# Constant products on TensorE ahead of the first scores of two batches

## The chip, the cores and the metric

The kernel runs on one core of one Trainium2 chip. The metric is the device time of one launch in microseconds (us), less is better. It stands in float32 outside and uses float32, a 32-bit format for multiplication called fp32r here, and bfloat16 inside.

## The reference

The input x has 16 batch entries of 256 tokens by 256 features, and each entry has a condition vector of 64 numbers. Four layers follow one another, each steered by the condition:

```python
x = x + alpha * attention(gamma * rmsnorm(x) + beta)      # 16 heads of 16 features, softmax over 256 keys
x = x + f_alpha * swiglu(gamma_f * rmsnorm(x) + beta_f)   # hidden width 1024
x = x + int8_quantised(val * gelu(gate)) @ ternary(down_w).T
x = x + relu(x @ (Wd + dWd).T + bd) @ (Wu + dWu).T + bu   # dWd, dWu are products of the condition
out = (layernorm(x) * w + b + tanh(cond @ lin_w.T + lin_b)) * w + b
```

Only the softmax of the first layer matters for the change. The kernel takes the maximum of each row of scores off before the exponential.

## The kernel before

**A pipeline over batch entries.** The work is cut by batch entry (called batch from here). One call of `run(a, f, g, nxt)` on each engine does a stage: the attention of batch `a`, the feed-forward layer and the quantised layer's first part of batch `f` (one entry behind), the rest of batch `g` (two behind), and the first norm and projections of `nxt`. The stage of batch 0 has no `f` and no `g`, the stage of batch 1 has no `g`; from batch 2 on all are there, and 12 of the stages are one loop. `starts(b)` is true for batch 0 alone. So `starts(a)` means the first stage, and `starts(f)` the second one. Each engine has its own list of instructions, and semaphores order them across engines; on one engine the order is the written one.

**What TensorE does around the change.** In a stage, TensorE first runs ten steps with the gate and output products of `f` (L652, L666) and the sixteen products `max_scores` of `a` (L593), from which VectorE takes row maxima (L1306). Step 7 ends with `max_turn` (L599), which transposes the maxima. ScalarE copies them to `max_rows` (L997), and two transfers on the sync engine's queue (L400) put them as a row into `q_stack`. In the meantime TensorE does the norm product of `nxt` (`norm_a`, L553) and, in the first two stages only, products called `hyper_product` (L756) that make the adapters' weights. After that come `scores(a, 0)` to `scores(a, 2)` (L611), whose first one waits for both the copy and the transfers:

```python
if h == 0:
    pe.wait_ge(max_dma.sem, max_dma.at(b))
    pe.wait_ge(max_row.sem, max_row.at(b))
if h >= 3 and h != 6:
    pe.wait_ge(s_exp.sem, s_exp.at(b, h - (2 if h < 6 else 3)))
```

Each head's score is turned by ScalarE into probabilities (`exps`, L1005), and the scores from head 3 on wait for those exponentials. In the second stage `norm_g(f)` (L676) stands between the scores of heads 4 and 5, and waits for a square on ScalarE (L958). Then `attend` (L621) multiplies four heads' probabilities with the values, and three more such turns follow, with hyper products between them in the first stage after every turn and in the second after turns 2 and 3.

**What ScalarE does in that place.** In the first stage its list is: the guess of the next norm (L962, L964), the copy of hyper product 3 (L1104) with its store, the issue of two loads of weights (`raw_load`, L1112), and then the exponentials. In the second stage it is: the copy of hyper product 12, a table load (L1142), the guess, the copy of hyper product 13 and its store (L1104, L286), and then the exponentials, with the square after the second one.

**The bank.** PSUM bank 2 holds in turn the value projection, every third of the `max_scores` products, and from `attend` on the outputs of turns 0 and 1. `max_turn` has waited for all sixteen reductions, so between it and `attend` nothing is read from bank 2 in the first two stages, and `attend` starts its sums anew.

Of the kernel before, what the change touches and what calls it, by code (L numbers as in the profile page):

```python
# [23 lines left out]
NB, T, D = 16, 256, 256  # L24
# [54 lines left out]
def build(nc, xT, condT, w_cond, w_qkvT, w_oT, w_ghT, w_outT, out_b, w_upT, w_downT,  # L79
          w_hyper, head_rows, adapt_w, adapt_b, bd, bu, ln_w, ln_b, lin_b, ident_in, out):  # L80
    with ExitStack() as ctx:
        def sb(name, shape, dt=F32, stack=ctx):
            return stack.enter_context(nc.sbuf_tensor(name, shape, dt))
# [4 lines left out]
        bank = [ctx.enter_context(nc.psum_tensor(f"bank{i}", [P, 512], F32)) for i in range(8)]  # L88

        def halves(i):  # L90
            return bank[i][:].rearrange("p (a n) -> p a n", a=2)
# [9 lines left out]
        w_qkv = sb("w_qkv", [P, DC, 3 * D])  # L101
# [20 lines left out]
        mean_w = sb("mean_w", [P, P])  # L122
# [176 lines left out]
        def maxima(c):  # L299

            return range(0, 3) if c == 0 else range(2 * c + 1, 2 * c + 3)
# [4 lines left out]
        def starts(b):  # L306

            return b is not None and not b.follows()

        with nc.Block() as block:  # L310
# [239 lines left out]
            def _(pe):  # L550
                def mean(at, src):
                    for c in range(DC):
                        mm = pe.matmul(at, mean_w[:], src[:, c, :], start=(c == 0), stop=(c == DC - 1))  # L553
                    return mm
# [25 lines left out]
                def max_scores(b, n):  # L580
                    pair, qt = n // 2, n % 2
                    if n == 0:
                        pe.wait_ge(stack_dma.sem, stack_dma.at(b))

                    if n == 0:
                        pe.wait_ge(qk_lo.sem, qk_lo.at(b, 1))
                    if n == 1:
                        pe.wait_ge(qk_lo.sem, qk_lo.at(b, 2))
                    if n == 2:
                        pe.wait_ge(v_ready.sem, v_ready.at(b))  # L590
                    if n >= 3:
                        pe.wait_ge(max_red.sem, max_red.at(b, n - 2))
                    pe.matmul(bank[n % 3][:], q_stack[:, pair, qt * P:(qt + 1) * P],  # L593
                              k_stack[:, 2 * pair:2 * pair + 2, :], start=True, stop=True).then_inc(max_mm.sem, 1)
# [46 lines left out]
                def gate(b, c):  # L641
                    if c == 0:
                        pe.wait_ge(n2_dve.sem, n2_dve.at(b))
                        pe.wait_ge(n2_hi.sem, n2_hi.at(b))
                    if c >= 2:
                        pe.wait_ge(g_dve.sem, g_dve.at(b, c - 1))
                    at = halves(4 + c % 2)
                    for x in range(2):
                        n = 0
                        for w, h in ((gh_hi, h2_hi), (gh_lo, h2_hi), (gh_hi, h2_lo)):  # L650
                            for d in range(DC):
                                mm = pe.matmul(at[:, x, :], w[:, d, x * F + c * P:x * F + (c + 1) * P], h[:, d, :],  # L652
                                               start=(n == 0), stop=(n == 5))
                                n += 1
                    mm.then_inc(g_mm.sem, 1)
# [44 lines left out]
                def q_turn(b, t):  # L700
                    pe.wait_ge(q_dve.sem, q_dve.at(b, 7 * t + 7))
                    at = bank[7 - t][:].bitcast(BF16).rearrange("p (c n) -> p c n", n=P)
                    if t == 1:
                        pe.wait_ge(u_dve.sem, u_dve.at(b))
                    for c in range(FC):
                        mm = pe.transpose(at[:, c, :], q_int[:, c * P:(c + 1) * P], ident_bf[:])
                    mm.then_inc(qT_mm.sem, 1)

                def mlp_down(b, t):
                    pe.wait_ge(u_dve.sem, u_dve.at(b))  # L710
                    pe.wait_ge(qT_dve.sem, qT_dve.at(b))
                    for c in range(FC):
                        mm = pe.matmul(halves(7)[:, t, :], q_T[:, t, c, :], down[:, c, :], start=(c == 0), stop=(c == FC - 1))  # L713
                    mm.then_inc(d_mm.sem, 1)
# [25 lines left out]
                def ln_var(b):  # L740
                    pe.wait_ge(n4_act.sem, n4_act.at(b, 1))
                    mean(bank[6][:, 0:T], sq4).then_inc(n4_pe.sem, 1)

                def by_act(n):
                    return n if n < HYPER_DVE[0] else n - len(HYPER_DVE)

# [14 lines left out]
                def run(a, f, g, nxt):  # L761
                    if starts(f):
                        pe.wait_ge(abs_mm.sem, 1)
                        pe.wait_ge(ternary.sem, TERNARY)
                        pe.wait_ge(cond_out.sem, 16)
                        pe.wait_ge(w_hi.sem, 2)
                        pe.wait_ge(w_lo.sem, 8)
                        pe.wait_ge(small_in.sem, 16 * 6)

                    for c in range(FC + 2):  # L770
                        if f and c < FC:
                            gate(f, c)
                        if g and c == 1:
                            q_turn(g, 0)
                        if g and c == 6:
                            q_turn(g, 1)
                        if a and c < FC - 1:
                            for n in maxima(c):
                                max_scores(a, n)
                        if a and c == FC - 1:  # L780
                            if starts(a):
                                pe.wait_ge(small_in.sem, 16 * 6)
                            max_turn(a)
                        if nxt and c == FC:
                            if f:
                                pe.wait_ge(g_dve.sem, g_dve.at(f, 7))
                            norm_a(nxt)
                        if f and c >= 2:
                            ffn_out(f, c - 2)
                        if a and c == FC - 2:  # L790
                            max_scores(a, 15)
                        if starts(a) and c in (7, 9):
                            hyper_product(c // 2 - 1)
                        if starts(f) and c in RUN1:
                            hyper_product(8 + RUN1.index(c))
                    if g:
                        mlp_down(g, 0)
                    if a:
                        for h in range(0, 3):
                            scores(a, h)  # L800
                    if g:
                        mlp_down(g, 1)
                    if a:
                        for h in range(3, 5):
                            scores(a, h)
                    if f:
                        norm_g(f)
                    for t in range(4):
                        if a:
                            if t == 2 and f:  # L810
                                pe.wait_ge(n3_dve.sem, n3_dve.at(f))
                            if t == 0:
                                for h in range(5, 8):
                                    scores(a, h, nxt)
                            elif t == 3 and nxt:
                                project_v(nxt, 0)
                            attend(a, t)
                        if starts(a):
                            hyper_product(4 + t)
                        if starts(f) and t >= 2:  # L820
                            hyper_product(12 + t)
                        if g and t < 3:
                            (y_turn, adapter_down, adapter_up)[t](g)
                        if a and t < 2:
                            for h in range(4 * t + 8, 4 * t + 12):
                                scores(a, h)

                    if nxt:
                        project_qk(nxt)
                    if g:  # L830
                        ln_mean(g)
                    if a:
                        if starts(a):
                            pe.wait_ge(wo_in.sem, 16)
                        project(a)
                    if g:
                        ln_var(g)
                    if nxt and not a:
                        project_v(nxt, 0)
                    if a:  # L840
                        norm_f(a)
                    if nxt:
                        project_v(nxt, 1)
                    if f:
                        for n in range(8):
                            up(f, n)
# [935 lines left out]
```

## Time and profile before

| what | value |
|---|---|
| time, median of 3 runs | 1051.48 us (1051.34 to 1051.81) |
| time of the profiled execution | 1048.74 us |
| its span, first to last instruction | 1046.9 us |
| mean granted TensorE clock | 0.967 of full speed |
| TensorE matmul busy | 979.8 us, 94% of the span |
| VectorE busy | 751.2 us, 72% |
| ScalarE busy | 554.0 us, 53% |
| GpSimd busy | 192.0 us, 18% |

The span leaves out what lies around the first and last instruction, 1048.74 - 1046.9 = 1.8 us. PE is TensorE's matmul side, PEld its weight loads, DVE VectorE, ACT ScalarE, POOL GpSimd, and SP the sync engine; a q behind an engine's name is its own issuing side. A clock of 0.50 is 1.2 GHz and 1.00 is 2.4 GHz. A float32 product of the program shows as two matmul entries in the profile, an fp32r product as one.

### The profile page before, as it was taken

Reading aid. Unit: us, or ns where it says so; the run is one execution under the profiler, and the core shown is the slowest. Engines: PE = TensorE matmul, PEld = TensorE weight load, DVE = VectorE, ACT = ScalarE, POOL = GpSimd, SP = SyncE. Lnnn points to the kernel's source line nnn. Section 1 sums busy time; section 2 is a strip of 40 time slices with the busy share of each in tenths; the row PEclk is TensorE's granted clock in tenths of the full one; section 3 lists DMA queues with packets and bytes.
Section 4 is the critical chain, followed back from the end, with each engine's and each line's share of the span. In section 5 each row is a group of like instructions: output and inputs, shape, how many; then the busy total and the mean of one; then the engine's idle time right before and its main releaser. Section 6 shows DMA issues by size and latency. Waiting matters only on the chain.

```text
span 1046.9 us, 20910 instructions
## 1 busy us (share of the span) xinstructions
PE 979.8 (94%) x6674; PEld 801.0 (77%) x6674; DVE 751.2 (72%) x1720; ACT 554.0 (53%) x1166; POOL 192.0 (18%) x246
## 2 busy tenths in 40 slices
PE   5585989999999999999999999999999999998995
PEld 4243758888797978888897979788887979786783
DVE  3736467777787878787777778787777878786646
ACT  2163364655546474656555473746555464736442
POOL 1411331112020201111020201121120202011220
PEclk9577999999999999999999999999999999999998
DMA  8994533040302213040403112040404022130000
GB/s 273 280 366 146 202 147 107 2 143 2 120 22 83 59 41 101 1 141 1 141 1 109 33 60 81 21 121 1 141 1 130 12 82 60 41 92 2 21 21 11
DMA packets 78320, 89.43 MB, mean 85 GB/s; under 512 B 18688, under 2 KB 64912, under 8 KB 75664
## 3 DMA queue, kind: packets, MB, share of 16 engines
q1 hardware_dynamic: 72640, 63.86, 20.5%
q0 software_dynamic: 2304, 16.78, 4.3%
q10 hardware_dynamic: 3344, 8.39, 2.3%
q8 instruction: 18, 0.29, 0.1%
q14 instruction: 14, 0.11, 0.0%
HBM read 63.14 MB, written 25.31 MB: 84 GB/s over the span
## 4 chain that ended last, share of the span: by engine, by line
PE 72%; issue 10%; DVE 8%; DMA 5%; ACT 2%; SPq 2%; POOL 1%; DVEq 0%; ACTq 0%; POOLq 0%
PE bank L652 15%; PE bank L696 12%; PE bank L666 8%; PE bank L611 6%; PE bank L621 6%; PE bank L593 5%; PE bank L567 5%; PE bank L553 3%; PE bank L713 2%; PE bank L576 2%; PE bank L676 1%; PE bank L733 1%; PE bank L727 1%; DVE probs L1297 1%; DMA par_a<-cond_dram 1%
## 5 line engine op out<-in xcount | busy, mean ns | idle before, releaser
L1306 DVE TENSOR_REDUCE neg_max<-bank 128x2 f32<-128x512 f32 x256 | 162.1, 684 | 0.9 <-PE bank L593 0.9
L495 POOL TENSOR_TENSOR act_lo<-act_f,act_hi 128x256 fp32r<-128x256 f32 x120 | 89.4, 750 | 392.6 <-ACT act_hi L1048 392.6
L1005 ACT ACTIVATE probs<-bank 128x512 f32<-128x512 f32 x256 | 139.7, 598 | 25.7 <-PE bank L611 21.0
L1042 ACT ACTIVATE silu_g<-bank 128x256 f32<-128x256 f32 x128 | 49.2, 385 | 193.3 <-PE bank L652 193.2
L1084 ACT ACTIVATE gelu_g<-bank,r 128x256 f32<-128x256 f32 x128 | 60.9, 476 | 93.7 <-PE bank L696 92.0
L652 PE MATMUL bank<-h_hi,gh_hi 128*128 128x256 f32 x512 | 103.9, 285 | 4.6 <-DVE h_lo L1369 4.6
L652 PE MATMUL bank<-h_lo,gh_hi 128*128 128x256 f32 x512 | 103.5, 284 | 0.0
L652 PE MATMUL bank<-h_hi,gh_lo 128*128 128x256 f32 x512 | 103.3, 283 | 0.0
L1375 DVE TENSOR_TENSOR act_f<-bank,silu_g 128x256 f32<-128x256 f32 x128 | 53.8, 421 | 63.4 <-ACT silu_g L1042 63.4
L593 PE MATMUL bank<-k_stack,q_stack 128*128 128x512 f32 x256 | 87.8, 430 | 7.8 <-DMA k_stack<-k_dram 6.5
L652 PEld LDWEIGHTS bank<-h_hi,gh_hi 128*128 128x128 f32 x512 | 83.3, 190 | 13.1 <-issue 8.3
L696 PE MATMUL bank<-up_hi,h_hi 128*128 128x512 f32 x256 | 86.4, 419 | 2.0 <-DVE y L1279 1.2
L611 PE MATMUL bank<-q_stack,k_stack 128*128 128x256 f32 x512 | 84.6, 304 | 3.3 <-ACT probs L1005 2.3
L1413 DVE TENSOR_TENSOR act_u<-bank,gelu_g 128x256 f32<-128x256 f32 x128 | 54.1, 422 | 46.3 <-ACT gelu_g L1084 43.1
L472 POOL TENSOR_TENSOR xc<-xc,y 128x512 f32<-128x512 f32 x15 | 19.3, 1289 | 347.6 <-DVE y L1279 347.6
L696 PE MATMUL bank<-up_hi,h_lo 128*128 128x512 f32 x256 | 80.0, 394 | 0.0
L696 PE MATMUL bank<-up_lo,h_hi 128*128 128x512 f32 x256 | 80.0, 393 | 0.0
L652 PEld LDWEIGHTS bank<-h_hi,gh_lo 128*128 128x128 f32 x512 | 79.5, 191 | 0.0
L652 PEld LDWEIGHTS bank<-h_lo,gh_hi 128*128 128x128 f32 x512 | 79.4, 190 | 0.0
L611 PEld LDWEIGHTS bank<-q_stack,k_stack 128*128 128x128 f32 x512 | 69.2, 195 | 11.2 <-ACT probs L1005 5.1
L666 PE MATMUL bank<-act_hi,fo_hi 128*128 128x256 f32 x256 | 75.5, 295 | 0.9 <-POOL act_lo L495 0.7
L666 PE MATMUL bank<-act_hi,fo_lo 128*128 128x256 f32 x256 | 71.5, 279 | 0.0
(190 smaller groups left out, 2048.2 us busy)
## 6 DMA issues: line engine op xcount, KB each, us to landing
hyper<-w_hyper POOLq DMA_DIRECT2D x16, 1024.0 KB, 7.4
q_stack<-q_dram SPq DMA_DIRECT2D x96, 128.0 KB
k_stack<-k_dram SPq DMA_DIRECT2D x96, 128.0 KB
q_dram<-probs SPq DMA_DIRECT2D x16, 512.0 KB, 2.8
k_dram<-probs SPq DMA_DIRECT2D x16, 512.0 KB, 3.6
x_res<-xT SPq DMA_DIRECT2D x16, 256.0 KB, 2.8
x_in<-xT SPq DMA_DIRECT2D x15, 256.0 KB, 2.8
out<-xc SPq DMA_DIRECT2D x15, 256.0 KB, 2.5
```

What stands on the lines that cost most here:

```text
L495: pool.tensor_tensor(act_lo[:, c % 3, :], act_f[:, c % 2, :], act_hi[:, c % 3, :].bitcast(F32), ALU.subtract).then_inc(g_lo.sem, 1)
L593: pe.matmul(bank[n % 3][:], q_stack[:, pair, qt * P:(qt + 1) * P], k_stack[:, 2 * pair:2 * pair + 2, :], start=True, stop=True).then_inc(m ...
L611: mm = pe.matmul(halves(SCORE_BANKS[h])[:, k, :], k_stack[:, h, k * P:(k + 1) * P], q_stack[:, h // 2, :], start=True, stop=True)
L621: mm = pe.matmul(at[32 * j:32 * j + 32, t % 2, :], v_aug[:, k, 4 * t + j, :], probs[:, (4 * t + j) % SLOTS, k, :], start=(k == 0), stop=(k ...
L652: mm = pe.matmul(at[:, x, :], w[:, d, x * F + c * P:x * F + (c + 1) * P], h[:, d, :], start=(n == 0), stop=(n == 5))
L666: mm = pe.matmul(halves(3)[:, m, :], w[:, c, m * P:(m + 1) * P], h[:, c % 3, :], start=(c == 0 and m == 0 and n == 0), stop=(c == FC - 1 a ...
L696: mm = pe.matmul(halves(7 - n % 2), h[:, d, t * P:(t + 1) * P], both, start=(i == 0), stop=(i == 5))
L1005: act.activation(probs[:, h % SLOTS], halves(SCORE_BANKS[h]), ACT.Exp, scale=float(H / D) ** 0.5).then_inc(s_exp.sem, 1)
L1084: act.activation(gelu_g[:, n % 2, :], halves(7 - n % 2)[:, 1, :], ACT.Gelu, scale=r3[:, t:t + 1])\
L1306: dve.tensor_reduce(neg_max[:, qt, :, pair:pair + 1].rearrange("p a o -> p (a o)"), halves(n % 3), AX_X, ALU.max, negate=True).then_inc(ma ...
L1375: dve.tensor_tensor(act_f[:, c % 2, :], halves(4 + c % 2)[:, 1, :], silu_g[:, c % 2, :], ALU.mult)\
L1413: dve.tensor_tensor(act_u[:, t, c * UW:(c + 1) * UW], halves(7 - n % 2)[:, 0, :], gelu_g[:, n % 2, :], ALU.mult).then_inc(u_dve.sem, 1)
```

## The change

A function `keep_busy(n)` is added on TensorE. It issues n float32 products of the constant matrix `mean_w` (128x128) with 256 columns of the weights `w_qkv`, into the first half of bank 2. Nothing reads what they write, and they neither wait for a semaphore nor signal one. Three are issued in the first stage and six in the second, each time right ahead of the scores of head 0. Nothing is removed.

```diff
+                def keep_busy(n):
+
+                    for _ in range(n):
+                        pe.matmul(bank[2][:, 0:T], mean_w[:], w_qkv[:, 0, 0:T], start=True, stop=True)
+
 ...
                     if g:
                         mlp_down(g, 0)
+                    if starts(a):
+                        keep_busy(3)
+                    if starts(f):
+                        keep_busy(6)
                     if a:
                         for h in range(0, 3):
                             scores(a, h)
```

## Rows read from the trace of the kernel before

**Rows 1.** The page: TensorE's total, its clock in 40 slices, the last chain's shares.
```profile
PE 979.8 (94%) x6674; PEld 801.0 (77%) x6674; DVE 751.2 (72%) x1720; ACT 554.0 (53%) x1166; POOL 192.0 (18%) x246
...
PEclk9577999999999999999999999999999999999998
...
PE 72%; issue 10%; DVE 8%; DMA 5%; ACT 2%; SPq 2%; POOL 1%; DVEq 0%; ACTq 0%; POOLq 0%
```

**Rows 2.** Busy time in chosen stretches (columns in the first line).
```profile
core 0: us, PE busy (x) PEld busy (x) DVE busy (x) ACT busy (x) POOL busy (x), PEclk, DMA share, GB/s
57.10:61.75 4.65, 3.94 (x12) 1.38 (x12) 0.85 (x2) 3.07 (x5) 0.00 (x0) 0.50 0.96 363
61.75:62.69 0.94, 0.01 (x1) 0.01 (x1) 0.87 (x3) 0.60 (x1) 0.53 (x1) 0.50 0.02 8
62.69:66.40 3.71, 3.48 (x14) 3.18 (x15) 1.00 (x3) 2.48 (x6) 0.00 (x0) 0.50 0.77 237
133.98:136.08 2.10, 0.01 (x2) 0.01 (x1) 1.47 (x4) 1.60 (x5) 2.08 (x4) 1.00 0.21 20
97.80:107.30 9.50, 8.49 (x33) 5.78 (x34) 2.31 (x4) 1.31 (x3) 0.00 (x0) 0.50 0.49 146
```

**Rows 3.** The same view, three stretches of 1 us in which the clock changes.
```profile
66.00:67.00 1.00, 1.00 (x10) 0.84 (x13) 0.00 (x0) 1.00 (x3) 0.00 (x0) 0.81 1.05 438
138.00:139.00 1.00, 1.00 (x7) 1.00 (x7) 1.00 (x1) 0.74 (x3) 1.00 (x2) 0.53 1.02 426
141.00:142.00 1.00, 1.00 (x11) 0.64 (x6) 0.86 (x5) 0.44 (x1) 0.00 (x0) 0.76 1.00 426
```

**Rows 4.** Timeline of TensorE, first stage (start, duration, instruction, idle before it).
```profile
57.80 2.07 PE L553 MATMUL bank<-h,mean_w 128*128 128x256 f32 x4 [2.30 <-ACT h L958]
59.81 1.94 PE L756 MATMUL bank<-hyper,cond_t 128*32 128x512 f32 x8
62.69 1.65 PE L611 MATMUL bank<-q_stack,k_stack 128*128 128x256 f32 x6 [0.94 <-DMA q_stack<-few_rows]
64.57 2.32 PE L611 MATMUL bank<-q_stack,k_stack 128*128 128x256 f32 x10 [0.23 <-ACT probs L1005]
66.82 1.07 PE L621 MATMUL bank<-probs,v_aug 128*32 128x256 f32 x16
```

**Rows 5.** Timeline of ScalarE over the same stretch.
```profile
62.81 1.01 ACTq L1112 DMA_DIRECT2D w_raw<-w_upT  x2
63.92 3.55 ACT L1005 ACTIVATE probs<-bank 128x512 f32<-128x512 f32 x7 [1.51 <-PE bank L611]
68.02 0.60 ACT L1005 ACTIVATE probs<-bank 128x512 f32<-128x512 f32 x1 [0.55 <-PE bank L621]
```

**Rows 6.** Timelines of TensorE and ScalarE, second stage.
```profile
132.01 1.06 PE L756 MATMUL bank<-hyper,cond_t 128*32 128x512 f32 x8
133.00 0.98 PE L611 MATMUL bank<-q_stack,k_stack 128*128 128x256 f32 x6
...
134.99 0.34 ACTq L286 DMA_DIRECT2D delta_dram<-hyper_s  x1
135.43 1.09 ACT L1005 ACTIVATE probs<-bank 128x512 f32<-128x512 f32 x2 [0.47 <-ACT hyper_s L1104]
```

**Rows 7.** The chain that ended last, second stage (start, duration, piece).
```profile
136.08 0.99 PE bank L611 x4
...
137.08 1.05 PE bank L676 x8
138.14 1.43 PE bank L611 x6
139.57 1.87 PE bank L621 x16
141.44 1.28 PE bank L611 x8
```

**Rows 8.** Timeline of TensorE, float32 products of 128x256 at either clock.
```profile
87.01 3.58 PE L629 MATMUL bank<-o_norm,w_o 128*128 128x256 f32 x8 [5.38 <-DVE o_norm L1343]
...
149.77 3.72 PE L567 MATMUL bank<-h,w_qkv 128*128 128x256 f32 x16
```

**Rows 9.** The chain that ended last, early in the second stage.
```profile
101.71 1.65 PE bank L593 x3
103.36 1.87 PE bank L756 x8
105.22 2.58 PE bank L652 x12
```

## The prediction

> **What bounds the kernel now.** I read the page first. TensorE is busy 94% of the span, the last chain runs through it for 72% of the span, and its clock is well below full speed only in three of the first four of the forty slices, up to 105 us [rows 1]. The change acts in two places of the first two stages, at 62 and at 133 us, and a gain or a loss made there is handed on to the end by a TensorE that is busy in nine tenths of nearly every later slice. Then I read the busy time and the granted clock stretch by stretch around the two places [rows 2, 3], next the timelines of TensorE and ScalarE there, to see who waits for whom [rows 4 to 6], and the chain of the last end through the second place [rows 7]. The reader is to see three things. In the first stage TensorE waits 0.94 us for the row of maxima, all of it at half clock, and is granted the full clock only at about 66.4. In the second stage it doesn't wait for the row at all: the scores of heads 0 to 2 start at 133.00, on the heels of the hyper product. It idles 2.10 us afterwards, from 133.98 to 136.08, because ScalarE has its own queue to work off before the first exponential, and about 2 us behind this idle time the clock falls.
>
> **The change, part by part.** Nothing is taken away and nothing else is moved. Nine products are added to TensorE's list, with no transfer and no wait. What can change is when the scores start and what clock TensorE has.
>
> *What one product costs.* It is float32, 128x256, two entries. At full clock, eight of them took 3.72 us, 0.465 us each [rows 8]. At half clock two took 2.07 us with their end, 1.03 each [rows 4], and four took 3.58 us, 0.90 each [rows 8]. I take 0.465 and 0.90 us; 1.03 is the upper bound.
>
> *First stage, three products.* They can start when the hyper product is through, at about 61.7 [rows 4]. All at half clock they end at 61.7 + 2.7 = 64.4 (64.8 by the upper price), 1.7 us behind the 62.69 at which the scores start now. All at full clock they end at 63.1. Which it is depends on when the clock rises. In the trace it rose at 66.38 (the slice from 66 to 67 has a mean of 0.81, so 0.38 us of it at half) [rows 3], 3.7 us after work resumed at 62.69, and in that stretch TensorE was busy 3.48 of 3.71 us; before the gap it had been busy 3.94 of 4.65 us without a rise [rows 2]. With the gap filled TensorE works without a stop from 57.80 on. The same 3.7 us counted from there give 61.5 as the early case, and the end of the products, 64.4, as the late one. I take the middle, 63.0: 1.3 us at half clock are 1.45 products, the other 1.55 take 0.7 us, and the scores start at 63.7, 1.0 us late. But ScalarE issues two loads until 63.82 and starts the exponentials at 63.92 [rows 5], although the first scores, begun at 62.69, were long there. The first pair of scores at full clock takes about 0.4 us, so the exponentials start at 64.1, 0.2 us late. They come every 3.55/7 = 0.51 us, and the scores of head 7 wait for the fourth: it ends at 64.1 + 4 x 0.51 + 0.1 = 66.2, and `attend` can start at 66.5 where it started at 66.82, since the ten scores that took 2.32 us at half clock are no longer the limit [rows 4]. ScalarE's eighth exponential, which waited 0.55 us for `attend` [rows 5], moves by as much. Gain of the first stage: 0.3 us. Its ends: a rise at 64.4 puts the exponentials at 64.4 + 0.5 = 64.9, 1.0 us late, of which the faster scores give 0.5 back, a loss of 0.5; a rise at 61.5 leaves the exponentials at 63.92 and gains 0.5. If the clock did not rise sooner at all, the loss would be the whole 1.0.
>
> *Is it handed on?* From `attend` to the end of the stage TensorE, VectorE and ScalarE take turns with nothing from outside in the chain, and the k stack's transfers hang on that chain too; I count it in full.
>
> *Second stage, six products.* At full clock they take 6 x 0.465 = 2.8 us, from 133.0 to 135.8 [rows 6]. The scores of heads 0 to 2, which were covered, now follow them: the first pair is there at 135.8 + 0.4 = 136.2. ScalarE would have been ready at 135.43 (it came from a store issued at 134.99) [rows 6], so the exponentials start 0.8 us late. That is a sure cost, and what is queued behind it is the fourth score at 136.9 in place of 136.08. What may come back is the clock. It fell at 138.06 (mean 0.53 in that slice) and rose at 141.48 (mean 0.76) [rows 3]. What TensorE did before the fall was 2.10 us of nothing [rows 2], two heads of scores, and then 1.05 us of one-column products [rows 7]. The six products and the scores fill the gap up to about 136.8, and I expect no fall. The chain of the stage then reads: 0.99 us for the two heads, which ScalarE paces and which stay; 1.05 for L676; 0.98 in place of 1.43 for six scores, the price of the same six at 133.00 [rows 6]; 1.07 or less in place of 1.87 for `attend` [rows 4, 7]; 1.2 in place of 1.28 for the next eight scores. That is 0.45 + 0.80 + 0.1 = 1.35 us saved against 0.8 lost, a gain of 0.55 us. The ends: 0.8 us lost when the clock would not have fallen anyway or falls all the same; 1.35 us saved with a delay of 0.5, a gain of 0.85, when ScalarE's queue catches up.
>
> The Trainium skill's page TensorE: Matmul & The Clock Gate, section Why this matters for your kernels, warns only of idle gaps longer than either of these two. By that advice the clock would need no filler here, and the nine products would be cost alone, 1.8 us by the sums above, where the rows with the fall at 138.06 give a gain. The trace of before disagrees for the second place, where a gap of 2.10 us and little work behind it came before a fall.
>
> *Sum.* 0.3 + 0.55 = 0.85 us less, rounded to 0.9. The profiled execution took 1048.74 us (span 1046.9 and 1.8 around it) and would come to 1047.8 (span 1046.0). The median of the three runs is 2.7 us above the profiled execution; I take the same 0.9 off it: 1050.6 us.
>
> **The rivals.**
> *Cost alone.* The clock in the two places does not follow the filled gaps: it rises no sooner in the first and, in the timed runs, is at full speed in the second with or without the products. Then the first scores and with them the exponentials are 1.0 us late in the first stage and 0.8 us in the second: slower by 1.8 us, 1053.3 us. For it speaks that after 97.80 TensorE was busy 8.49 of 9.50 us and the clock stayed at half all the while [rows 2], so work with small gaps doesn't raise it at once, and that the median run is not the profiled one. Against it speaks that the work is without any gap from 57.80 on. It decides when the rise in the first stage comes later than about 64: from there the exponentials wait for more than the scores give back.
>
> *Nothing.* The two places cancel, one gaining what the other loses, or the early arrival is eaten by a fixed point behind (a load of hyper weights that the second stage waits for). Within 0.3 us, 1051.5 us.
>
> *The clock later on.* The second stage starts 0.3 to 0.5 us sooner, and the stretch at half clock from 97.80 to 107.30 becomes shorter, as the first rise comes before the second group of products. The chain there holds 1.65 + 1.87 + 2.58 = 6.1 us at half clock [rows 9]; at full clock they would be some 0.95 + 1.0 + 1.6, 2.5 us less. With the 0.9 that makes 3.4 us, 1048.1 us. For it speaks only that work without a gap raised the clock in under 4 us elsewhere [rows 2]; against it, that nothing in that stretch is changed. The same mechanism can lengthen such a stretch.
>
> **How the numbers follow.** My forecast, a gain of 0.3 to 1.6 us, has a chance of 0.5; cost alone (0.3 to 1.8 us slower) 0.2; nothing 0.18; the clock later on 0.12, half of it beyond 2 us of gain. This kernel's measurement tells about 0.2%, 2.1 us, from no change. Of these cases only the last one reaches beyond it downward: 0.06 for its half and 0.02 for the upper ends of both gains with a shorter stretch at half clock. Upward it takes cost alone with the upper price, 3 x 0.13 = 0.4 us more, or a longer stretch at half clock: 0.05, out of the 0.2. The rest, 0.87, is the same. Downward the range reaches into the last rival, to 2.4 us of gain, and leaves out 0.06; upward it reaches to 1.3 us of loss and leaves out the end of cost alone, about 0.1: 1049.1 to 1052.8. The forecast's own range, the gain of 0.3 to 1.6 us, is 1049.9 to 1051.2.
>
> **What would show it right or wrong.** In the profile after, the first stage should show six entries of float32 products from 61.7 to about 63.7, the clock rising between 61.5 and 64.4 in place of 66.4, exponentials from about 64.1, and `attend` at about 66.5. In the second stage there should be twelve entries over 2.8 us, exponentials about 0.8 us later against the hyper product than now, no stretch at half clock behind them, and the end of the first `attend` about 4.1 us behind the start of head 3's scores in place of the 5.4 us between 136.08 and 141.44. The prediction is wrong if the clock still rises at 66 or later in the first stage, if it falls in the second, or if the stages behind the first 150 us differ in length.

## The result, and the profile after

| kernel | median | executions | ratio to before, 95% interval |
|---|---|---|---|
| before | 1051.55 us (1047.83 to 1053.51) | 8 | |
| changed | 1046.82 us (1045.76 to 1049.59) | 8 | 0.996 (0.9944 to 0.9975) |

The changed kernel is faster by 4.2 us (ratio; 2.6 to 5.9), and its median is 4.7 us lower. 1046.82 us lies 2.3 us below the range, which ended at 1049.1. The table shows something else that the three runs ahead of the prediction hid: executions of the kernel before spread over 5.7 us, and the profiled one (1048.74) was near the fast end. The profiled execution of the changed kernel took 1046.61 us with a span of 1044.8, so the pair of traces differs by 2.1 us only.

The page of the changed kernel: TensorE's busy time and its clock in 40 slices, against [rows 1].

```profile
PE 981.2 (94%) x6692; PEld 803.5 (77%) x6692; DVE 751.1 (72%) x1720; ACT 554.0 (53%) x1166; POOL 192.1 (18%) x246
...
PEclk9578999999999999999999999999999999999997
```

The 18 new entries are there and the clock differs by a tenth in one early slice and in the last. Nothing else can be read at that scale.

**First place.** Timeline of TensorE and then of ScalarE in the changed kernel, against [rows 4, 5] (start, duration, instruction, idle before it). Lines behind the new function are 5 to 9 higher than before; L747 are the new products, and L1014 the exponentials.

```profile
57.41 2.07 PE L553 MATMUL bank<-h,mean_w 128*128 128x256 f32 x4 [1.83 <-ACT h L967]
59.41 1.94 PE L761 MATMUL bank<-hyper,cond_t 128*32 128x512 f32 x8
61.28 2.59 PE L747 MATMUL bank<-w_qkv,mean_w 128*128 128x256 f32 x6
63.52 1.06 PE L611 MATMUL bank<-q_stack,k_stack 128*128 128x256 f32 x6
...
66.70 1.07 PE L621 MATMUL bank<-probs,v_aug 128*32 128x256 f32 x16
...
62.42 0.98 ACTq L1121 DMA_DIRECT2D w_raw<-w_upT  x2
64.14 3.54 ACT L1014 ACTIVATE probs<-bank 128x512 f32<-128x512 f32 x7 [2.13 <-PE bank L611]
```

Slices of 1 us of the changed kernel in which the clock rises, the second one for the stretch treated below (columns as in [rows 2]):

```profile
63.00:64.00 1.00, 1.00 (x6) 0.86 (x6) 0.34 (x2) 0.00 (x0) 0.00 (x0) 0.80 0.62 90
100.00:101.00 1.00, 0.73 (x4) 0.43 (x3) 0.00 (x0) 0.23 (x1) 0.00 (x0) 0.53 0.80 236
```

The idle time of 0.94 us is gone and the clock rises at 63.40 (mean 0.80 from 63 to 64) in place of 66.38. But from hyper product 3 to `attend` it is 66.70 - 59.41 = 7.29 us, and before it was 66.82 - 59.81 = 7.01: in this pair of executions the first place loses 0.3 us.

**Second place.** The same two engines in the changed kernel, against [rows 6, 7].

```profile
129.40 1.06 PE L761 MATMUL bank<-hyper,cond_t 128*32 128x512 f32 x8
130.39 2.86 PE L747 MATMUL bank<-w_qkv,mean_w 128*128 128x256 f32 x12
132.90 1.06 PE L611 MATMUL bank<-q_stack,k_stack 128*128 128x256 f32 x6
134.17 0.99 PE L611 MATMUL bank<-q_stack,k_stack 128*128 128x256 f32 x4 [0.21 <-ACT probs L1014]
135.18 1.05 PE L676 MATMUL bank<-mean_w,sq 128*128 128x1 f32 x8
136.09 0.96 PE L611 MATMUL bank<-q_stack,k_stack 128*128 128x256 f32 x6
136.98 1.07 PE L621 MATMUL bank<-probs,v_aug 128*32 128x256 f32 x16
...
132.37 0.34 ACTq L286 DMA_DIRECT2D delta_dram<-hyper_s  x1
133.52 1.09 ACT L1014 ACTIVATE probs<-bank 128x512 f32<-128x512 f32 x2 [1.18 <-PE bank L611]
```

The idle time of 2.10 us is filled, ScalarE waits 1.18 us where it waited 0.47, the clock does not fall, and from the start of `attend` to the next scores it is 1.00 us in place of 1.87 [rows 7]. From the end of the last hyper product to the projection (L567, at 146.38 and 149.77) it is 15.99 us in place of 16.77.

**In between.** The place arrives 2.6 us sooner, and that is not the work of the products. The chain at the start of the second stage in the changed kernel, against [rows 9] (start, duration, piece):

```profile
101.72 0.97 PE bank L593 x3
102.69 0.99 PE bank L761 x8
103.68 1.62 PE bank L652 x12
```

The stack of k arrives at 101.72 as it did at 101.71, and the gate products ahead of it start at 97.83 as they did at 97.80. Yet here the clock rises at 100.9 and there at 107.3. The same work, begun at the same time, met the full clock 6.4 us earlier in this execution. That is where 2.6 us of the pair's difference were made, and 1.3 us of it were lost again behind the second stage, where the clock fell in the drain for 6.8 us in place of 3.4.

One pair of traces can't tell what the change gives, then. I cut each profile into stretches and took more profiles.

### The profile page after: what moved, and what is told of

It is laid out like the page before. It is cut to its first block, busy times and chain, and to the rows that moved or that the text cites. A ratio compares the mean times of both kernels' runs of the same rounds, so it can differ in the third digit from the quotient of the medians.

```text
span 1044.8 us, 20946 instructions
## 1 busy us (share of the span) xinstructions
PE 981.2 (94%) x6692; PEld 803.5 (77%) x6692; DVE 751.1 (72%) x1720; ACT 554.0 (53%) x1166; POOL 192.1 (18%) x246
## 4 chain that ended last, share of the span: by engine, by line
PE 75%; issue 9%; DVE 8%; DMA 4%; ACT 2%; POOL 1%; SPq 1%; DVEq 0%; ACTq 0%; POOLq 0%
PE bank L652 15%; PE bank L696 14%; PE bank L666 8%; PE bank L611 6%; PE bank L621 5%; PE bank L593 5%; PE bank L567 4%; PE bank L553 3%; PE bank L713 2%; PE bank L576 2%; PE bank L761 2%; DMA hyper<-w_hyper 2%; PE bank L676 1%; PE bank L638 1%; PE bank L733 1%
## 5 line engine op out<-in xcount | busy, mean ns | idle before, releaser
L1014 ACT ACTIVATE probs<-bank 128x512 f32<-128x512 f32 x256 | 139.7, 599 | 25.2 <-PE bank L611 22.6
L593 PE MATMUL bank<-k_stack,q_stack 128*128 128x512 f32 x256 | 87.1, 427 | 8.0 <-DMA k_stack<-k_dram 5.9
```

What stands on the lines that cost most here:

```text
L1014: act.activation(probs[:, h % SLOTS], halves(SCORE_BANKS[h]), ACT.Exp, scale=float(H / D) ** 0.5).then_inc(s_exp.sem, 1)
```

## The experiments

Five stretches, each between two starts on TensorE: the **first place** from hyper product 3 to the first stage's projection (L567); **to the stack**, from there to the second stage's first `max_scores` (L593); **to the last hyper product**, from there to its end; the **second place**, from there to the second stage's projection; and **the rest**, to the end of the span. All from the timelines, in us. Times of rise and fall of the clock are worked out from stretches of 1 us, as in [rows 3].

| profile | 3 products in the first stage | products in the second | first place | to the stack | to the last hyper product | second place | the rest |
|---|---|---|---|---|---|---|---|
| before | no | none | 18.10 | 23.80 | 31.29 | 16.77 | 897.1 |
| before_again | no | none | 19.61 | 23.72 | 30.61 | 18.19 | 897.9 |
| before_third | no | none | 19.38 | 23.97 | 30.68 | 18.18 | 896.2 |
| three_only | yes | none | 17.82 | 23.82 | 31.14 | 16.66 | 898.5 |
| six_dense | yes | six, elsewhere | 18.13 | 23.87 | 28.78 | 18.13 | 901.9 |
| six_only | no | six | 17.76 | 23.67 | 28.83 | 15.99 | 898.5 |
| changed | yes | six | 18.37 | 23.94 | 28.67 | 15.99 | 898.4 |
| after_again | yes | six | 17.90 | 23.72 | 31.33 | 15.99 | 897.7 |
| after_third | yes | six | 17.75 | 23.80 | 29.33 | 15.98 | 899.0 |
| fill_more | yes | six | 17.53 | 23.86 | 30.26 | 15.98 | 898.7 |
| moved_four | yes | four, behind | 18.24 | 23.81 | 28.79 | 15.29 | 899.2 |
| ends_filled | yes | four, behind | 18.01 | 23.97 | 28.72 | 15.28 | 895.4 |
| gap_two | yes | four, behind | 17.91 | 23.97 | 29.84 | 15.29 | 895.1 |
| all_filled | yes | four, behind | 18.25 | 23.73 | 28.68 | 15.28 | 896.7 |

**The kernel before once more.**

> The kernel before, unchanged, profiled once more. Its executions spread over 5.7 us (1047.83 to 1053.51) and the profiled one, 1048.74, was near the fast end. Theory A (the places where the clock rises and falls in the first two stages differ from execution to execution, and the typical one is worse than the one profiled): this profile shows other times of rise and fall, with a span that differs by the half-clock work it holds, one to three us. Rival B (the spread comes from elsewhere, transfers for instance): rise at 66.4 and 107.3 and fall at 138.1 as before, whatever the span.

Measured: the profile took 1051.11 us (span 1049.3); median 1051.55 (1046.31 to 1053.85, 12 executions), against 1050.08 of 35 others of the same kernel (ratio 1.0004, 0.9988 to 1.0021). The clock rose at 69.0 in the first place, and in the second it was at half from 137.3 to 144.1 in place of 138.1 to 141.5. Timeline of TensorE in both places:

```profile
62.15 1.65 PE L611 MATMUL bank<-q_stack,k_stack 128*128 128x256 f32 x6 [0.99 <-DMA q_stack<-few_rows]
63.99 2.62 PE L611 MATMUL bank<-q_stack,k_stack 128*128 128x256 f32 x10 [0.20 <-ACT probs L1005]
66.55 1.94 PE L621 MATMUL bank<-probs,v_aug 128*32 128x256 f32 x16
...
137.25 1.84 PE L676 MATMUL bank<-mean_w,sq 128*128 128x1 f32 x8
138.95 1.63 PE L611 MATMUL bank<-q_stack,k_stack 128*128 128x256 f32 x6
140.51 1.94 PE L621 MATMUL bank<-probs,v_aug 128*32 128x256 f32 x16
142.37 2.00 PE L611 MATMUL bank<-q_stack,k_stack 128*128 128x256 f32 x8
```

In the trace I predicted from, these took 1.07 us for the first `attend` [rows 4] and, counted as pieces of the chain, 1.05, 1.43, 1.87 and 1.28 for the last four [rows 7]. So both places can cost 1.4 to 1.5 us more than they did there, with the same instructions. Theory A stands: 19.61 and 18.19 us against 18.10 and 16.77.

**The two parts by themselves.**

```diff
-                    if starts(f):
-                        keep_busy(6)
```

> Only the three products of the first stage. Theory A (most of the 4.7 us is made by the first stage's products, since the work there then has no gap and the full clock comes sooner and more surely): 2 to 4 us faster than before, rise of the clock between 61 and 64.5 in the profile. Rival B (most is made in the second stage): within 1 us of before.

```diff
-                    if starts(a):
-                        keep_busy(3)
```

> Only the six products of the second stage. Theory A (the first stage makes most): 0.5 to 1.5 us faster than before, the exponentials of the second stage 0.7 us later behind the last hyper product, no fall of the clock behind them. Rival B (the second stage makes most): 2 to 4 us faster. If both kernels of one part come out at under 1 us, the two parts need each other.

Measured: three products alone 1048.64 us, ratio 0.9986 (0.9974 to 0.9998); six alone 1048.10 us, ratio 0.9988 (0.9977 to 0.9998). Each gives about 1.4 us (0.2 to 2.7), neither shows as the main part, and the forecast of 2 to 4 us for one of them missed. The profiles show how each works: with the three, the clock rose at 62.6 and `attend` ran at full clock; with the six, the second place took 15.99 us, and the exponentials followed 0.7 us later behind the hyper product. In the six-only profile the transfer left only 0.32 us of idle time ahead of the first scores (1.06 us more followed behind them, ahead of head 3), the clock rose at 63.9, and that place took 17.76 us with no product in it: the three do not always have something to fill.

**More filling in the first stage.** Ten products ahead of the output projection and nine ahead of the second stage's first gate products, all into bank 6 (`fill` is `keep_busy` with another bank):

```diff
                     if nxt:
                         project_qk(nxt)
+                    if starts(a):
+                        pe.wait_ge(hyper_ev_dve.sem, 3)
+                        fill(10)
...
                     if nxt:
                         project_v(nxt, 1)
+                    if starts(a):
+                        fill(9)
```

> The changed kernel with two more fillings in the first stage, into bank 6: ten products in the idle time of 5.4 us ahead of the output projection, nine in that of 4.6 us ahead of the second stage's first gate products. Theory A (half-clock work between 87 and 107 us costs time): no half clock from 64 to the end of the second stage, 1.5 to 3 us faster than the changed kernel (1044 to 1045.5). Rival B (that work hides behind VectorE and transfers): within 0.7 us of the changed kernel, or slower where the products are late.

Measured: 1048.60 us (11 executions), ratio 0.999 (0.9978 to 1.0002), so no gain over the changed kernel can be seen. The output projection now took 1.97 us at full clock in place of 3.58 [rows 8], and the way to the stack of k stayed at 23.86 us: that work hides behind VectorE and the transfers of k. Timeline of TensorE at the start of the second stage, the first line from the kernel before and the others from this one:

```profile
101.71 1.65 PE L593 MATMUL bank<-k_stack,q_stack 128*128 128x512 f32 x3 [1.01 <-DMA k_stack<-k_dram]
104.60 0.96 PE L593 MATMUL bank<-k_stack,q_stack 128*128 128x512 f32 x3 [3.92 <-DMA k_stack<-k_dram]
105.50 1.94 PE L766 MATMUL bank<-hyper,cond_t 128*32 128x512 f32 x8
```

The first gate products were through sooner, so the wait behind them grew from 1.01 to 3.92 us, and the clock fell at 105.5, in the middle of the work that does bind. Rival B holds: a stretch made faster ahead of a fixed arrival turns into idle time, and here the idle time took the clock along.

**The changed kernel twice more.**

> The changed kernel, unchanged, again. The kernel before came out at a median of 1050.08 in 35 new executions against 1051.55 in 8, so the 4.7 us of the first comparison may be partly luck. Theory A (each place gives 1 to 1.5 us, as the kernels with one part did: ratios 0.9986 and 0.9988): ratio 0.997 to 0.9985, 1.5 to 3 us. Rival B (the two parts together give more than their sum): ratio at or below 0.996.

> The kernel before, a third profile. In four profiles without the six products the second place (end of the last hyper product to the start of the projection) took 16.66, 16.77, 18.13 and 18.19 us, in four with them 15.98 or 15.99. Theory A (the fall of the clock there is the rule, for 3.4 or for 6.8 us): again one of the two, 16.6 to 16.8 or 18.1 to 18.2. Rival B (the clock often stays up without them): about 15.3, as with four moved products.

> The changed kernel, a third profile. Theory A: second place 15.99 once more; first place (start of hyper product 3 to the start of the projection) 17.5 to 18.4, against 17.76, 18.10 and 19.61 in the three profiles without the three products. Rival B: a value outside of these.

Measured: the changed kernel 1046.89 us (12 executions), ratio 0.9971 (0.9955 to 0.9987), and 1047.53 us (8), ratio 0.9971 (0.9953 to 0.999); the kernel before 1050.32 us (8), ratio 1.0001. So the gain is 3.0 us (1.4 to 4.7 in the first repeat, 1.0 to 4.9 in the second), less than the first comparison said. The second place took 15.99 and 15.98 us with the six products and 18.18 without; the first took 17.90 and 17.75 with the three and 19.38 without. Theory A held in all, but the third profile of the kernel before showed a way in the first place that I had not counted. Busy time and clock in it (columns as in [rows 2]), and its timeline of TensorE:

```profile
60.62:63.76 3.14, 3.04 (x14) 1.31 (x14) 1.97 (x4) 1.49 (x3) 0.53 (x1) 0.50 0.36 140
63.76:67.16 3.40, 2.12 (x13) 1.53 (x12) 0.75 (x3) 2.42 (x6) 0.00 (x0) 1.00 0.90 260
67.16:70.58 3.42, 3.42 (x26) 0.99 (x24) 0.00 (x0) 1.71 (x4) 0.00 (x0) 0.50 1.03 431
...
65.39 2.03 PE L611 MATMUL bank<-q_stack,k_stack 128*128 128x256 f32 x10 [1.27 <-ACT probs L1005]
67.35 1.94 PE L621 MATMUL bank<-probs,v_aug 128*32 128x256 f32 x16
```

The clock rose at 63.8, then TensorE idled 1.27 us for ScalarE, and the clock was taken back at 67.2 just as `attend` began.

The mean granted clock of each execution says the same of those that were not profiled. Of the 110 executions of the kernel before that were taken with these experiments, the 13 with a mean clock of up to 0.960 have a median of 1052.9 us, and the 22 with 0.966 or more one of 1047.9. The 20 executions of the two repeats of the changed kernel all lie at 0.967 to 0.972, with a median of 1047.3. The spread goes with the clock; which fall or rise made it in an execution without a profile stays open.

**Four products behind the scores.** The six go; four stand where the idle time is:

```diff
                     if a:
                         for h in range(0, 3):
                             scores(a, h)
+                    if starts(f):
+                        keep_busy(4)
```

> Three products as before in the first stage; in the second, four in place of six and behind the scores of heads 0 to 2, where TensorE idles 2.10 us. Theory A (what pays in the second stage is that the idle time is filled; the delay of the exponentials, 0.7 us, is pure loss): the scores start right behind the hyper product, head 3's scores 2.9 to 3.1 us behind them as before (3.08), no fall of the clock, and 15.3 us from the end of the hyper product to the projection in place of 15.99; 0.5 to 0.8 us faster than the changed kernel. Rival B (the delay costs nothing): the same as the changed kernel.

Timeline of TensorE, second place:

```profile
130.88 0.98 PE L611 MATMUL bank<-q_stack,k_stack 128*128 128x256 f32 x6
131.70 1.89 PE L747 MATMUL bank<-w_qkv,mean_w 128*128 128x256 f32 x8
133.96 0.99 PE L611 MATMUL bank<-q_stack,k_stack 128*128 128x256 f32 x4 [0.36 <-ACT probs L1014]
134.96 1.05 PE L676 MATMUL bank<-mean_w,sq 128*128 128x1 f32 x8
```

The second place takes 15.29 us, 0.70 less than with the six ahead, as forecast: head 3 follows the first scores after 3.08 us, as in the kernel before, and the clock holds. In the median nothing of it can be seen, 1048.15 us with a ratio of 0.9975 (0.9958 to 0.9992) against 0.9971 of the changed kernel on the same chip: 0.7 us is below what 12 executions resolve. So the delay that the change buys its clock with is 0.70 us, shown in the trace only.

**Six products where there is no gap.** The same six, taken from ahead of the scores and put ahead of the second stage's first up products, into bank 5 (`dense` is `keep_busy` with that bank):

```diff
+                    if starts(f):
+                        dense(6)
                     if f:
                         for n in range(8):
                             up(f, n)
```

> The three products of the first stage stay; the six of the second are put where TensorE has no gap, ahead of the first up products, into bank 5. Theory A (a product pays by the clock alone, at the gap): the six cost their own 2.8 us there and the second stage has its fall of the clock again: 2.8 us slower than the kernel with the three products alone (about 1051.4 against its 1048.6). Rival B (more products anywhere help, for the shift against the clock's changes or for the load): no slower than 1 us above it.

Measured: 1051.29 us, ratio 1.0019 (1.0003 to 1.0034), against 0.9986 with the three products alone. Timeline of TensorE around the six:

```profile
155.94 2.75 PE L752 MATMUL bank<-w_qkv,mean_w 128*128 128x256 f32 x12
158.34 0.81 PE L696 MATMUL bank<-up_hi,h_hi 128*128 128x512 f32 x2
```

They cost 158.34 - 155.94 = 2.4 us of the path, and the second place had its fall back (18.13 us). 3.5 us between the two ratios, whose intervals don't overlap, are in size near 2.4 and a place that was 1.5 us dearer than in the three-only profile; those 1.5 us are of two single profiles. Rival B falls: it isn't more products as such that pay.

**The ends filled too.** The four moved products, and the other idle times behind which the clock fell (the second number of `fill` is the bank):

```diff
+                        if not nxt:
+                            fill(5, 0)
                         project(a)
...
+                    fill(3, 5)
                     tail_turn(f, 0)
+                    fill(3, 5)
                     tail_down(0)
```

> The kernel with four moved products, with five more in the last stage's idle time of 2.67 us ahead of the output projection, and three and three in the drain's idle times of 1.62 and 1.91 us around the first turn of the quantised values. Theory A (the falls at 964 to 967 and at 1026 to 1029 in every profile so far come behind these gaps, and cost 0.6 and 0.5 to 1.4 us): neither fall, 1 to 2 us faster than the kernel with four moved. Rival B (the end is bound by VectorE and ScalarE): within 0.4 us.

Measured: 1044.06 us (1041.93 to 1046.87, 6 executions), ratio 0.9945 (0.9923 to 0.9966): 5.8 us faster than before. That is 3.2 us below the kernel with the four moved products by the ratios, where 1 to 2 had been expected, with intervals that overlap. Timelines of TensorE, the changed kernel's last stage and drain first, this kernel's behind it:

```profile
963.14 2.48 PE L629 MATMUL bank<-o_norm,w_o 128*128 128x256 f32 x8 [2.67 <-DVE o_norm L1352]
965.41 1.91 PE L553 MATMUL bank<-adapt,mean_w 128*128 128x256 f32 x4
...
1028.09 1.89 PE L867 MATMUL bank<-down,q_T 128*128 128x256 bf16 x8 [0.36 <-DVE q_T L1578]
```

```profile
961.51 1.99 PE L629 MATMUL bank<-o_norm,w_o 128*128 128x256 f32 x8 [0.51 <-DVE o_norm L1361]
963.35 1.03 PE L553 MATMUL bank<-adapt,mean_w 128*128 128x256 f32 x4
...
1025.18 1.05 PE L874 MATMUL bank<-down,q_T 128*128 128x256 bf16 x8 [0.56 <-DVE q_T L1587]
```

Neither fall is left, though one remained at 1004 and one at 1034.8 behind the last filling. Over all profiles the fall in the drain, between 1024 and 1031, stands in all eleven without these fillings and in none of the three with them. The one between 961 and 970 is weaker evidence: it stands in eight of the eleven and in none of the three. `before_again`, `before_third` and `after_again` fell between 1007 and 1013 instead, against what the expectation says of every profile. The rest of the span took 895.4 us, against 896.2 to 899.2 in ten of the eleven profiles without these fillings (the eleventh holds the six dense products). By the means, 898.1 us in the ten and 895.7 in the three with the fillings, that is 2.4 us. The same idea, put where the end of the kernel idles, gives about as much as the change itself.

**Two more versions.** One adds two products behind the second stage's first gate products. The other takes five there, nine ahead of these gate products, and two ahead of the first stage's norm:

```diff
                         if f and c < FC:
                             gate(f, c)
+                        if starts(f) and c == 0:
+                            pe.wait_ge(hyper_ev_dve.sem, 3)
+                            fill(2, 6)
```

> The kernel with the ends filled, and two more products behind the second stage's first gate products, where TensorE waits some 1.0 us for the stack of k. From that stack's first use to the end of the last hyper product it took 28.7 to 28.8 us where the clock had risen by 101.5, and 30.6 to 31.3 where it rose at 106 to 107. Theory A (the gap of 1 us in the half-clock work decides that): 28.6 to 29.5 us, and a median 0.5 to 1.5 us below the 1044.06 of the kernel with the ends filled. Rival B (it is the place of the work against the clock's changes alone): either of the two values, and the same median.

> The kernel with the ends filled, and products in three more gaps: two ahead of the norm of the first stage, nine ahead of the second stage's first gate products, five behind these. Theory A (half-clock work is worth what it costs over full clock only where TensorE is the bound): no half clock between the first rise and the drain, 28.7 us from the first use of the stack of k to the end of the last hyper product each time, 1 to 2 us faster than the kernel with the ends filled. Rival B: no gain over it, since the transfers of k bound the first part.

Measured: with the two, 1043.91 us (9 executions), ratio 0.9943 (0.9922 to 0.9965), 0.15 us below the ends filled, so nothing of the 0.5 to 1.5 us expected. The clock rose at 104.5 and that stretch took 29.84 us, between its two usual values and above the forecast. `after_third` has the rise at 104.5 and 29.33 us without these two products, so whether the gap of 1 us has a part in it is not shown. With all of them, 1041.68 us (1041.13 to 1048.60, 7 executions), ratio 0.9918 (0.9892 to 0.9944), 8.6 us faster than before and the fastest kernel here; over the ends-filled kernel it is 2.4 us in the medians, with intervals that overlap. The stretch to the last hyper product took 28.68 us, as theory A said, but half clock was left elsewhere, from 61.1 to 68.0 and from 88.4 to 95.3. Its one profile is the slowest of its seven executions, since the parameters of the first norm landed late:

```profile
56.10 1.91 PE L747 MATMUL bank<-w_qkv,mean_w 128*128 128x256 f32 x4
62.20 2.07 PE L553 MATMUL bank<-h,mean_w 128*128 128x256 f32 x4 [4.20 <-ACT h L984]
```

In the profiles here that norm product starts between 56.6 and 62.2. This is a second source of the spread, and the two products ahead of it bring it no sooner, since it waits for ScalarE, which waits for a transfer.

## Why the prediction was right or wrong

**What it had right.** In the second place each mechanism is in the traces: the six products push the first scores by 2.51 us (forecast 2.8, at 0.418 us a product in place of the 0.465 taken) and the exponentials by 0.70 us (forecast 0.8), the clock does not fall, and the end of `attend` is there 3.8 us behind the start of head 3's scores (4.1). That the scores of the second stage did not wait for the row at all, and that the idle time was behind them, is confirmed by the kernel with the four moved products. That a gain of the first place is handed on fits too: from its end to the stack of k it took 23.67 to 23.97 us in all fourteen profiles.

**The first place only looks right.** Its times are near the forecast, the scores at 63.52 (63.7) and the exponentials at 64.14 (64.1), but by luck: hyper product 3 started 0.40 us sooner in this execution, at 59.41 in place of 59.81. Counted from there the scores came after 4.11 us (forecast 3.89), the exponentials after 4.73 (4.29) and `attend` after 7.29 (6.69; 7.01 before). The gap was filled and the clock did rise sooner, but `attend` did not follow.

**Which step failed: the size of what the clock costs without the products.** The term "0.45 + 0.80 + 0.1 = 1.35 us saved" was read from one fall of the clock, that of [rows 3, 7], and the term of the first place from one rise. In the two further profiles of the kernel before and in the one with six dense products the fall lasted 6.8 us in place of 3.4, and the place took 18.13 to 18.19 us. Over the five profiles without filling the second place has a mean of 17.59 us; with the six it is 15.98 or 15.99 in all five. The gain is 1.6 us where I wrote 0.55. With the delay of 0.70 us added, what the clock gave back is 2.3 us and not 1.35. The first place has a mean of 18.71 us over the four profiles without the three products (17.76 to 19.61) and of 17.99 over the ten with them (17.53 to 18.37): 0.7 us where I wrote 0.3. That second difference is the less certain one, since it rests on two of the four, 19.38 and 19.61, and the other two lie among the ten. In the pair of the first comparison it was 0.3 us slower, because the rise came 4.0 us behind the start of hyper product 3, and I had put it at 3.2. Together the places give 2.3 us, not 0.85.

**And the step from the execution to the median.** "I take the same 0.9 off it" treated the profiled execution as a copy of the median one. It was 2.7 us faster than the median, which was in plain sight, and the difference was to be found in just the places that the change touches: it was an execution in which the clock happened to cost little there. A change that makes the good case the rule gains more on the median than on a good execution. This explains a part of the miss only. The range reached to a gain of 2.4 us, for the sake of the last rival, and would have held the 2.3 us of the two places. The repeats lie 0.6 us beyond that and the first comparison 1.8, and no term of the prediction accounts for these. One of its own signs of being wrong came too: the stages behind the second differ in length, by 1.3 us. But between kernels that are the same there they took 896.2 to 899.2 us, so the change need not be the cause.

**Cost alone.** It has fallen as a description of the usual execution. Without filling, the clock fell in the second place in each of five profiles, and with filling in none of nine. Where its cover is missing there is a price: 0.70 us for the delay (0.8 was worked out), 2.4 us for six products in dense work. The Trainium skill's page TensorE: Matmul & The Clock Gate, section Why this matters for your kernels, warns of idle gaps longer than these, and by that the clock should have stayed up. In this kernel the 2.10 us and the one-column products behind them came before a fall five times out of five, and the traces decide.

**The clock later on.** The rise at 100.9 in place of 107.3 did happen in the first changed profile, and the sum of that rival, 2.5 us, is what it was worth (2.6). But the cause I gave it, an earlier arrival, was not there: the gate products started at 97.80 and 97.83. `after_again` had the late rise again (31.33 us), and `six_only` the early one without the three products. It varies from execution to execution, and an effect of the change on it is not shown. The Trainium skill's page TensorE: Matmul & The Clock Gate, in Part 1: The HAM clock gate (the "warmup" mystery), says that the chip's look at activity isn't tied to the kernel's start, so the time of a transition moves from run to run. The traces fit with that: the same stretch of code took 28.7 to 31.3 us.

**Open.** The two places explain 2.3 us. The repeats measured 3.0 us (1.4 to 4.7), which fits, and the first comparison 4.2 (2.6 to 5.9), which leaves 0.3 us or more. Something may be gained in the stretch to the last hyper product. TensorE's list is the same up to its end in seven profiles with the three products in the first stage and no further filling there, with a mean of 29.54 us, and in four without them, with 30.35. The 0.8 us would make the sum 3.1, but the seven lie between 28.67 and 31.33 and the four between 28.83 and 31.29, so chance is not ruled out. That the clock's changes cause the 1.6 us of the second place is shown, by the moved and by the dense products; the 0.7 us of the first place and these 0.8 are not.

## What to carry to other kernels

When several executions of the same kernel differ by more than the change is worth, look first at which of them the trace shows, and cut two or three profiles of the same kernel into stretches before sizing a term: the mean of the place counts, not the one trace. Idle time of TensorE of 2 us can be dear behind it: the second place took 15.28 or 15.29 us with its gap filled and 16.66 to 18.19 without. Products without a use pay if they stand in the idle time itself: four behind the scores cost nothing, six ahead of them 0.70 us, and six in dense work 2.4 us. Fill where TensorE is the bound behind the gap; ahead of a fixed arrival the faster work only makes a longer wait.

## What the runs showed of the hardware that was not expected

- TensorE's clock changed at different times in executions with the same instructions: in the first place it rose to stay up at 66.4, 69.0 and 70.6 us in the three profiles of the kernel before, and the fall in the second stage lasted 3.4, 6.8 and 6.8 us.
- A rise can be taken back: in the third of them it came at 63.8, and the clock fell at 67.2 with 1.27 us of idle time in between.
- The two places alone account for 34.9, 37.8 and 37.6 us in these three, so for nearly 3 us of the spread of 5.7 us; the product of the first norm started between 56.6 and 62.2 us over all profiles, the latest of them behind a small transfer that landed late.
- A float32 product of 128x256 with constant weights took 0.418 us in a row of six at full clock, from the start of the first to the start of what follows (2.51 us for twelve entries). The 0.465 us of the prediction are a duration with its end; counted from start to start, the eight of the projection with changing weights took 0.445 us each in the kernel with more filling (3.56 us, from 80.74 to 84.30).
- The mean granted clock of an execution was a good guide to its time: 1052.9 us at up to 0.960 and 1047.9 at 0.966 or more, for the same kernel.
